# A node stage whose normalization statistics are used one turn later and whose engine programs are reordered

## What was changed

The group offsets go from ADD, SCALE, OUT = 4, 5, 6 to ADD, SCALE, SHIFT, OUT = 4, 6, 7, 8, and VectorE makes x1 at offset 3 in place of 2. Statistics of a batch are applied two steps after they were taken in place of one. The scaled rows go to a new buffer `y_out`, not back into `w`. VectorE's order becomes scale, x1, sum, statistics of y, statistics of v, inverse, halves, shift, spread, variance. TensorE's order becomes self matmul, `pV` matmuls, turning x1, turning x, edge work, `pU`; the `pV` matmuls move from offset 3 at the end of a step to offset 4 behind the self matmul. ScalarE takes the output rows first and the ReLU last. The waits of the self matmul, which the diff does not touch, are `pe.wait_ge(c_xt, g.n + 1)` and `need(pe, c_x1, g.n - 1)` at offset 1. The edge stage only gets its buffers passed explicitly (left out below).

```diff
-        ADD, SCALE, OUT = 4, 5, 6
+        ADD, SCALE, SHIFT, OUT = 4, 6, 7, 8
...
-        def tail_scale(dve, g, n, slot, B, residual):
+        def tail_scale(dve, g, n, slot, B, residual, rows_out):
...
             dve.wait_ge(t_w, g.n + 1)
             for j in range(QUAD):
-                w = B["w"][:, g.slot, j, :]
-                ins = dve.scalar_tensor_tensor(w, w, B["rs"][:, slot, NORM2, j:j + 1], residual[:, j, :],
+                ins = dve.scalar_tensor_tensor(rows_out[:, j, :], B["w"][:, g.slot, j, :], B["rs"][:, slot, NORM2, j:j + 1], residual[:, j, :],
                                                ALU.mult, ALU.add)
             ins.then_inc(t_y, 1)
...
-            need(pool, t_out, g.n - 3)
+            need(pool, t_y, g.n - 3)
...
+            y_out = sb("y_out", [P, 4, QUAD, F], F32, ctx)
...
                     def step(turn, k):
-                        g = at(turn, k, 3)
-                        if g.real:
-                            pe.wait_ge(c_x1, g.n + 1)
-                            need(pe, c_x1t, g.n)
-                            for j in range(QUAD):
-                                ins = pe.transpose(pX[:, j * P:(j + 1) * P], rows_of(x1, g)[:, j, :], ident[:, :])
-                            ins.then_inc(c_X, 1)
                         g = at(turn, k, 1)
                         if g.real:
                             pe.wait_ge(c_xt, g.n + 1)
...
                                 ins = pe.matmul(to[:, j * F:(j + 1) * F], x_t[:, g.slot % 2, j * P:(j + 1) * P],
                                                 w_self_id[:, :], start=False, stop=(j == QUAD - 1))
                             ins.then_inc(c_S, 1)
+                        g = at(turn, k, ADD)
+                        if g.real:
+                            pe.wait_ge(c_hid, g.n + 1)
+                            need(pe, t_v, g.n)
+                            pe.matmul(pV[:, :], ones_b[:, :], along(u2n3), start=True, stop=False)
+                            for j in range(QUAD):
+                                ins = pe.matmul(pV[:, j * F:(j + 1) * F], hid_t[:, g.slot % 2, j * P:(j + 1) * P],
+                                                w_u2[:, :], start=False, stop=(j == QUAD - 1))
+                            ins.then_inc(c_V, 1)
                         g = at(turn, k, 3)
                         if g.real:
-                            pe.wait_ge(c_x1t, g.n + 1)
-                            need(pe, c_hid, g.n)
-                            pe.matmul(pU[:, :], w_u1x[:, :], x1_t[:, g.slot % 2, :], start=True, stop=True).then_inc(c_U, 1)
+                            pe.wait_ge(c_x1, g.n + 1)
+                            need(pe, c_x1t, g.n)
+                            for j in range(QUAD):
+                                ins = pe.transpose(pX[:, j * P:(j + 1) * P], rows_of(x1, g)[:, j, :], ident[:, :])
+                            ins.then_inc(c_X, 1)
                         g = at(turn, k, 0)
                         if g.real:
                             pe.wait_ge(s_x[g.slot // 2], 16 * (g.turn + 1))
...
                             ins.then_inc(e_L, 1)
                         g = at(turn, k, 3)
                         if g.real:
-                            pe.wait_ge(c_hid, g.n + 1)
-                            need(pe, t_v, g.n)
-                            pe.matmul(pV[:, :], ones_b[:, :], along(u2n3), start=True, stop=False)
-                            for j in range(QUAD):
-                                ins = pe.matmul(pV[:, j * F:(j + 1) * F], hid_t[:, g.slot % 2, j * P:(j + 1) * P],
-                                                w_u2[:, :], start=False, stop=(j == QUAD - 1))
-                            ins.then_inc(c_V, 1)
+                            pe.wait_ge(c_x1t, g.n + 1)
+                            need(pe, c_hid, g.n)
+                            pe.matmul(pU[:, :], w_u1x[:, :], x1_t[:, g.slot % 2, :], start=True, stop=True).then_inc(c_U, 1)
                     steps(pe, step)
                 @block.scalar
...
                     act.wait_ge(c_zero, 2)
                     def step(turn, k):
+                        g, (n, slot, _) = at(turn, k, OUT), batch(turn, k, 2)
+                        if g.real:
+                            need(act, s_out[g.slot // 2], 16 * g.turn)
+                            tail_out(act, g, slot, B, y_out[:, g.slot], rows_of(o_out, g))
                         n, slot, real = batch(turn, k, 1)
                         if real:
                             before = at(turn, k, 2)
                             if before.real:
                                 act.wait_ge(b_sq, before.n + 1)
                             batch_root(act, n, slot, B, slice(NORM1, NORM3 + 1))
-                        g = at(turn, k, 3)
-                        if g.real:
-                            act.wait_ge(c_X, g.n + 1)
-                            need(act, c_U, g.n - 1)
-                            act.copy(x1_t[:, g.slot % 2, :], pX[:, :]).then_inc(c_x1t, 1)
                         g, (n, slot, _) = at(turn, k, 1), batch(turn, k)
                         if g.real:
                             act.wait_ge(c_S, g.n + 1)
...
                             ins.then_inc(b_sq, 1)
                         g = at(turn, k, 3)
                         if g.real:
-                            act.wait_ge(c_U, g.n + 1)
-                            need(act, c_V, g.n - 1)
-                            act.activation(hid_t[:, g.slot % 2, :], pU[:, :], ACT.Relu, bias=u1n_bias[:, 0:1]).then_inc(c_hid, 1)
+                            act.wait_ge(c_X, g.n + 1)
+                            need(act, c_U, g.n - 1)
+                            act.copy(x1_t[:, g.slot % 2, :], pX[:, :]).then_inc(c_x1t, 1)
                         g = at(turn, k, 0)
                         if g.real:
                             act.wait_ge(c_T, g.n + 1)
...
                             need(act, e_L, e)
                             need(act, e_kept[end], 16 * e)
                             act.copy(e_t[:, end, :], pE[:, :]).then_inc(e_ts[end], 1)
-                        g, (n, slot, _) = at(turn, k, OUT), batch(turn, k, 1)
-                        if g.real:
-                            need(act, s_out[g.slot // 2], 16 * g.turn)
-                            tail_out(act, g, slot, B, rows_of(o_out, g))
+                        g = at(turn, k, 3)
+                        if g.real:
+                            act.wait_ge(c_U, g.n + 1)
+                            need(act, c_V, g.n - 1)
+                            act.activation(hid_t[:, g.slot % 2, :], pU[:, :], ACT.Relu, bias=u1n_bias[:, 0:1]).then_inc(c_hid, 1)
                     steps(act, step)
                 @block.vector
...
                     dve.wait_ge(c_zero, 2)
                     def step(turn, k):
-                        b, a, c, f = at(turn, k, 2), at(turn, k, ADD), at(turn, k, SCALE), at(turn, k, OUT)
+                        b, a, c, f = at(turn, k, 3), at(turn, k, ADD), at(turn, k, SCALE), at(turn, k, SHIFT)
                         n, slot, real = batch(turn, k)
-                        before, old, had = batch(turn, k, 1)
+                        last, last_slot, had = batch(turn, k, 1)
+                        used, used_slot, _ = batch(turn, k, 2)
                         logits = has_edges(turn) and k == 3
+                        if c.real:
+                            need(dve, t_out, c.n - 3)
+                            tail_scale(dve, c, used, used_slot, B, rows_of(x1, c), y_out[:, c.slot])
+                        if b.real:
+                            dve.wait_ge(b_rs, used + 1)
+                            need(dve, s_x1[b.slot // 2], 16 * b.turn)
+                            need(dve, c_X, b.n - 3)
+                            for j in range(QUAD):
+                                ins = dve.scalar_tensor_tensor(
+                                    rows_of(x1, b)[:, j, :], pS[b.slot % 2][:, j * F:(j + 1) * F],
+                                    B["rs"][:, used_slot, NORM1, j:j + 1], beta_b[:, :], ALU.mult, ALU.add)
+                            ins.then_inc(c_x1, 1)
                         if a.real:
                             tail_add(dve, a, B, pV, c_V, a.n + 1, rows_of(x1, a))
+                        if c.real:
+                            dve.wait_ge(t_y, c.n + 1)
+                            stats(dve, y_out[:, c.slot], B["st"][:, slot, NORM3]).then_inc(b_st[NORM3], 1)
+                        if a.real:
                             dve.wait_ge(t_v, a.n + 1)
                             stats(dve, B["v"][:, a.slot % 2], B["st"][:, slot, NORM2]).then_inc(b_st[NORM2], 1)
-                        if had:
-
-                            need(dve, t_out, before - 6)
-                            batch_inverse(dve, before, old, B, slice(NORM1, NORM3 + 1))
-                            dve.wait_ge(b_rs, before + 1)
                         if logits:
                             dve.wait_ge(e_L, turn + 1)
```

(82 more changed lines are left out.)

## What the kernel has to compute

```python
def _layernorm(x, axis=-1, eps=1e-05):
    m = jnp.mean(x, axis=axis, keepdims=True)
    v = jnp.var(x, axis=axis, keepdims=True)
    return (x - m) / jnp.sqrt(v + eps)
...
# layer 1: S = x @ W_self plus relation messages; layer 2 (x is the normalized result):
upd = jnp.maximum(upd_in @ uW1 + ub1, 0.0) @ uW2 + ub2
upd = upd + x
... # layer norm of upd, times gamma, plus beta
x = _layernorm(x + _L0_gnn_ref(x, edge_index, edge_type_4, ...), axis=-1)
x = _layernorm(x + _L1_gnn_ref(x, edge_attr_2, ..., edge_index), axis=-1)
```

## Where the time went without the edit

| | before |
|---|---|
| median of 3 runs | 1547.9 us (1547.08 to 1551.82) |
| profiled execution, time / span | 1547.57 us / 1544.7 us |
| busy share PE / DVE / ACT / POOL | 70% / 81% / 53% / 57% |
| mean granted TensorE clock | 0.897 |
| HBM traffic over the span | 113 GB/s |

### One profiled run, no edit

How to read it: one execution, slowest core, us unless ns; L and a number is a source line. 1 busy time by engine, 2 the same in 40 slices (tenths; PEclk the granted TensorE clock), 3 DMA queues, 4 the chain that set the end, 5 groups by cost and what they waited for, 6 DMA issues and landing times. The chain is left out here.

```text
span 1544.7 us, 25958 instructions
## 1 busy us (share of the span) xinstructions
PE 1083.5 (70%) x6284; PEld 798.5 (52%) x6284; DVE 1247.6 (81%) x3956; ACT 825.7 (53%) x2229; POOL 886.9 (57%) x930
## 2 busy tenths in 40 slices
PE   0588887888888888311587778777776029999780
PEld 0476676666666766211464555545555016555550
DVE  3399999999999999899689988989988516777671
ACT  0488888788888888511056455555555013433331
POOL 1555555555555564100027777777777755777775
PEclk9999999999999999755599898998887559999995
DMA  2555455545554554310112222222221144444411
GB/s 62 155 186 181 165 186 173 183 170 173 193 177 156 189 177 160 108 28 2 48 48 80 74 67 68 69 87 74 67 68 43 34 116 132 129 126 127 126 45 35
DMA packets 94589, 173.47 MB, mean 112 GB/s; under 512 B 16086, under 2 KB 44539, under 8 KB 94534
## 3 DMA queue, kind: packets, MB, share of 16 engines
q1 hardware_dynamic: 77666, 141.12, 28.0%
q0 software_dynamic: 16256, 31.43, 7.4%
q10 hardware_dynamic: 616, 0.35, 0.1%
HBM read 90.16 MB, written 84.38 MB: 113 GB/s over the span
## 5 line engine op out<-in xcount | busy, mean ns | idle before, releaser
L450 POOL TENSOR_TENSOR n_w<-n_v,gamma_b 128x512 f32<-128x512 f32 x98 | 124.5, 1270 | 214.3 <-DVE n_v L425 214.3
L607 POOL DMA_INDIRECT e_rows<-in_x_dram,e_idx x200 | 197.8, 989 | 46.6 <-issue 36.1
L1241 POOL TENSOR_TENSOR ent<-ent 128x512 f32<-128x512 f32 x100 | 124.4, 1261 | 158.4 <-DVE ent L1138 156.4
L455 ACT ACTIVATE o_out<-n_w,n_nm,n_rs 128x128 f32<-128x128 f32 x392 | 161.4, 482 | 82.2 <-DVE n_nm L431 82.2
L1062 PE MATMUL bank<-w_rel,s_t 128*128 128x512 f32 x200 | 127.8, 749 | 84.2 <-DVE val L1129 74.7
L662 PE MATMUL bank<-x_t,w_u1x 128*128 128x512 f32 x196 | 109.5, 640 | 85.6 <-ACT x_t L711 85.6
L1257 POOL DMA_INDIRECT x_rows<-x_p,put_ix x100 | 114.3, 1143 | 27.8 <-issue 26.9
L1370 POOL DMA_INDIRECT xs_r<-x_rows,get_ix x100 | 102.3, 1023 | 28.3 <-issue 26.3
L1375 POOL DMA_INDIRECT out_dram<-o_e,out_ix x100 | 101.6, 1016 | 29.5 <-issue 27.7
L773 DVE SCALAR_TENSOR_TENSOR x<-bank,n_rs,beta_b 128x128 f32<-128x128 f32 x392 | 110.2, 344 | 10.2 <-DVE n_rs L420 9.1
L1220 DVE TENSOR_TENSOR_SCAN rel_t<-same_g,tails,bank 128x512 f32<-128x512 f32 x96 | 114.9, 1260 | 0.9 <-PE bank L1069 0.9
(11 more groups left out here) (256 smaller groups left out, 3078.5 us busy)
## 6 DMA issues: line engine op xcount, KB each, us to landing
x_in<-in_x_dram SPq DMA_DIRECT2D x49, 512.0 KB
x_rows<-x SPq DMA_DIRECT2D x48, 512.0 KB, 3.0
out_dram<-o_out SPq DMA_DIRECT2D x48, 512.0 KB, 2.8
src_columns<-e_t SPq DMA_DIRECT2D x25, 256.0 KB
dst_columns<-e_t SPq DMA_DIRECT2D x25, 256.0 KB
s_t<-src_columns SPq DMA_DIRECT2D x25, 256.0 KB, 3.4
same_g<-same_run SPq DMA_DIRECT2D x25, 256.0 KB, 3.2
d_t<-dst_columns SPq DMA_DIRECT2D x25, 256.0 KB, 2.8
```

Source lines behind the costliest of these rows:

```text
L450: pool.tensor_tensor(B["w"][:, g.slot], B["v"][:, g.slot % 2], along(gamma_b), ALU.mult).then_inc(t_w, 1)
L455: ins = act.activation(out_rows[:, j, :], B["w"][:, g.slot, j, :], ACT.Identity, bias=B["nm"][:, g.slot % 2, j:j + 1], scale=B["rs"][:, sl ...
L607: pool.indirect_dma_start(e_rows[:, 4 * end + j, :], None, x[:, :], bass.IndirectOffsetOnAxis(ap=e_idx[:, 4 * end + j:4 * end + j + 1], ax ...
L1241: pool.tensor_tensor(dest, en[:, :, a, 0:F], en[:, :, b, 0:F], ALU.add).then_inc(done, 1)
```

## A guess before measuring

VectorE was taken to set the 5.70 us step; less 0.4 gained, plus 2.65 stalled, gives 7.95 us. Over some 95 steps that is 214 us, taken as 207 with overlap: 1547.9 + 207, about 1755 us, between 1715 and 1815.

## Timing with the edit

New time over old: 1.1865, so slower.

The changed kernel takes 1837.68 us (median of 4 runs, 1835.16 to 1839.37) against 1547.97 us before: a ratio of 1.1865, 95% interval 1.1840 to 1.1889, or 289.7 us more.

What follows compares the result with a forecast made beforehand.

Steps and rivals of the forecast that it cites:

- this loop: Node stage: the self matmul waits for x1 of the same step, pV follows it, and VectorE's sum waits for pV; 2.25 us longer steps.
- the stall: VectorE between x1 and the sum: stands still for 1.28 us of pV, 1.27 us of self matmul and hand-overs, about 2.65 us.
- the upper end: Whole kernel: slowest time of the predicted range, 1815 us.
- A lower clock: TensorE: idle gaps may lower the granted clock from 1.00; at half, the two matmuls would cost as much again.
- the likeliest case: Whole kernel: 1547.9 + 207, about 1755 us; slower was given a chance of 0.95.
- The gain on VectorE: VectorE in the node stage: reordering wins back at most its idle 14.2 of 200 us, taken as 0.4 us a step.
- a little overlap: VectorE's small dependent operations: overlap that idle time does not count; a little allowed, 207 us expected against 214 us.
- The step of 5.70 us: Node stage before the change: time from one sum to the next, set by VectorE; forecast to become 7.95 us.
- 95 steps: Node stage: some 95 steps have both matmuls; at 2.25 us longer each, 214 us in all.
- nothing on VectorE can fill the gap: VectorE between x1 and the sum: its order is fixed, so no other work runs during the wait of about 2.65 us.

## Looking back

### Why the prediction was right in kind and too low in size

**The main cause.** The kernel became 289.7 us slower because the new order closes a loop of waits through two engines inside every step. The self matmul (x by W_self) overwrites a bank that is read, two groups earlier, when VectorE makes the normalized rows x1; with x1 moved from offset 2 to offset 3 that read falls into the same step. TensorE waits for it, does the self matmul, then the matmuls of the second update product `pV` placed behind it, and VectorE's sum of `pV` and x1, its next work after x1, waits for `pV`. The sum waited 333.9 us in all, while TensorE waited only 7.9 us for the ReLU, the other thing that `pV` needs. Putting the `pV` matmuls ahead of the self matmul, and nothing else, took 164.4 us off that wait and 165.3 us off the time; leaving TensorE alone and putting VectorE's scaling and statistics into the gap took 195.0 us off (one execution). The prediction said this loop in advance, and it held, with its cause, its place and its sign.

**Where the time went, as a sum.** The sums of two groups lay 5.86 us apart before and 8.79 us after, 2.93 us more. The wait adds 3.44 us a step; all else on VectorE falls from 5.86 to 5.35 us, a gain of 0.51 us. Over 97 distances that is 284 us; the remaining 6 us lie ahead of the first sum and behind the last.

**The term that was mis-sized: the stall.** The prediction put it at "about 2.65 us", 1.28 us for `pV`, 1.27 us for the self matmul and the hand-overs, all at the full clock, and forecast 2.25 us a step net, 207 us in all and 1755 us, with 1815 us as the upper end. It measured 3.44 us, and the kernel 1837.68 us. A lower clock was named ("idle gaps on TensorE may lower it") and left out of the likeliest case; the upper end left 60 us for it, about 0.6 us a step. It belonged in the sum: the loop itself makes TensorE stand still in every step. In one step after a pause of 1.86 us its eight float32 matmuls for the self product took 1.05 us and the stall was 2.56 us; in the next, after a pause of 3.98 us, they took 1.92 us and the stall was 4.54 us. Steps in which the clock changed midway lie between, and the mean is 3.44 us. The granted clock went from 1.00 to 0.87 between 100 and 300 us, a mean over stretches at 2.4 GHz and at 1.2 GHz. Three extra matmuls a step in that gap, their results unread, held it at 1.00: the stall came to 2.69 us, 0.04 us from the forecast, and the kernel took 1772.15 us in one execution. That lies inside the predicted range, so the 0.75 us of each stall that came with the lower clock are what carried the time out of it. The page "TensorE: Matmul & The Clock Gate" of the Trainium skill says in its section "What's actually happening" that "the default state is throttled, and activity releases the throttle"; the traces here agree, 1.05 against 1.92 us for the same matmuls.

**The other terms.** The gain on VectorE was put at 0.40 us from its idle time and "a little overlap"; it measured 0.51 us. The step of 5.70 us was one pair of sums; the mean of 97 was 5.86 us. The prediction then counted 95 steps and took 7 us off for that overlap, where 97 distances at 2.93 us count in full. The prediction's statement that nothing on VectorE can fill the gap, its order being fixed, was right: the statistics of the scaled rows, whose input lay ready, ran only after the sum. The same page of the Trainium skill, "TensorE: Matmul & The Clock Gate", calls VectorE's queue strictly first in, first out (section "Architectural detail: the array is 16× 32×32, not 1× 128×128"); the trace agrees, with ready work standing behind the sum for its 2.56 us.

**What the prediction did not see.** Behind the first loop stood further waits. With the `pV` matmuls ahead of the self matmul (1672.35 us) the sum still waited 169.5 us, now for the ReLU, which the change made ScalarE's last work behind the edge rows. With ScalarE's squares behind the ReLU as well, the kernel took 1694.50 us; with the edge rows, too, behind the first update product `pU` and the ReLU it took 1578.60 us. In that kernel ScalarE's copy of turned edge rows still waited 31.0 us for the store that empties its buffer, a wait that the kernel before does not have. SyncE's in-order program came late to that store: with it issued ahead of an x1 store, an output store and a load, and nothing else changed, the copy's wait was gone and the time fell by another 23.4 us, to 1555.23 us, 0.3% above the kernel before. That the output rows, two steps later than before, are what held SyncE fits the trace, where SyncE's wait for them rose from 116.8 us before to 326.5 us, but the three were not taken apart. So the late statistics and VectorE's new order cost nothing that these runs show; VectorE's own part of a step stayed at 5.3 to 5.5 us in all runs that kept its order, against 5.86 us before. What they gain was never cashed in: even in that last kernel `pV` is waited for 0.56 us a step, and whether an order of TensorE's program removes that too was not tried. Nor were the earlier store on the changed kernel alone, or a third bank for the self matmul with nothing else changed.

### What to carry to other kernels

When a stage of a software pipeline is moved one step later, follow every semaphore it signals back to its waiters: a bank that was free a step early is now freed in the same step, and either needs one more buffer (not tried here) or its next writer must stand behind all that the moved engine waits for, as `pV` ahead of the self matmul did here. Add up the time around each such loop of in-order programs; busy shares do not show it. And price work that will follow a new gap on TensorE at the lower clock as well as at the full one, for here the gap brought the lower clock with it.

### What the hardware showed that was not expected

A kernel got faster by more work on the engine that others waited for: 270.5 us of matmuls whose result nobody reads took the time from 1837.68 to 1772.15 us (one execution), since the granted clock in the node stage rose from 0.87 to 1.00. The reordering on VectorE, with no operation removed, was worth 0.51 us of a 5.86 us step, more than the 0.40 us in which the trace had shown that engine idle in one step. About 0.2 us of it came out of what counts as busy: between 100 and 300 us that is 185.80 of 200 us, 5.44 us of a step of 5.86 us, before, and 119.42 of 200 us, 5.25 us of a step of 8.79 us, after. Two rows of the kernel before show one place of it:

```profile
303.30 0.69 DVE L425 TENSOR_TENSOR n_v<-bank,x 128x512 f32<-128x512 f32 x1 [0.33 <-issue]
304.02 0.87 DVE L388 BATCH_NORM_STATS2 n_st<-n_v 128x6 f32<-128x128 f32 x4
```

The statistics of the sum, which need it, start 0.72 us after the sum does. In the kernel after, the statistics of the scaled rows stand there, which do not need the sum, and start 0.61 us after it (304.29 and 304.90), before it has ended. Where VectorE's order puts a sum's statistics directly behind it again, in the run with x1 first and the sum last (1642.66 us), the distance is 0.73 us (308.32 and 309.05), and VectorE's own part of a step is back at 5.77 us. Where the rest of the 0.2 us comes from was not taken apart.
